# A three-layer GNN kernel: the label product on 128 partitions, the last map's weights in three pieces, and the signs, adjacency loads and last slots in another order

## The chip, the cores and the metric

The kernel runs on one core of one Trainium2 chip. The time is the device time of one execution in microseconds (us); of several runs the median is given. A difference of two kernels is told as a ratio with its interval where one was measured.

## What is computed

128 graphs of 64 nodes with 256 features; each graph has an adjacency matrix of 0 and 1. A three-layer graph attention network on the normalised input is added to the input, and then one more map, with a table of label vectors that is summed over every node's adjacency row:

```python
h = relu(layernorm(x))
x = x + L0_gnn(h, adj)          # three layers
h = relu(layernorm(x))
out = h + einsum('bni,doi->bno', h, weights)
out = out + take(bias, adj, axis=0).sum(axis=2)
x = x + out

# one layer of L0_gnn
scores = leaky_relu(si[:, :, None] + sj[:, None, :] + attn_b[l], 0.2)
attn = softmax(where(mask, scores, -inf))
h = layernorm(x + attn @ x) * g1 + beta1
ff = gelu(h @ W1[l] + b1[l]) @ W2[l] + b2[l]
x = layernorm(h + ff) * g2 + beta2
```

The label term works for 16 labels: for each node the kernel counts how many entries of its adjacency row reach each label.

## The kernel before, in words

The 8192 rows are 16 groups of 512 rows (eight graphs, R = 4 tiles of 128 rows). A group goes through three layers, so there are 48 units of work, and each unit has a slot j. The order of the units over the slots is written out by hand (`ORDER`, L62): from slot 18 to slot 41 the layers go 0, 1, 2 in turn, so that a group ends (layer 2) in every third slot; groups 0 to 3 end in slots 8, 10, 12 and 14, two apart, and the last four in slots 44 to 47, the last three of them one apart. `apart()` (L92) gives this distance, 3 at most.

The program of each engine is one loop over j from -3 to 50, with an order of its own in each pass, and all engines are tied by semaphores. In the pass of slot j it handles at once the unit `now` of slot j, `w` (j + 1), whose attention is mixed and normalised to h, `s` (j + 2), whose scores are made, `e` (j + 3), which enters, and those that went before: `v` (j - 1), `a2` (j - 2) and `a3` (j - 3). A pass has eight steps c, one for each 128 of the 1024 hidden columns.

TensorE (L995 on): at each step the first product of chunk c (L1011, six multiplications of 512 columns: f16 operands are split in high and low halves and multiplied in three terms), and the second product of chunk c - 3 (L1024, twelve of 256 columns). Between these stand the transposing of the probabilities at step 0 (L1046, L1049), the mixing with x at step 1 (L1066), the spreading of `diag` at step 2 (L1074), and for a group that has ended: at step 7 of the slot `a2` the count product (L1106: eight multiplications of `pick`, 48 columns, with `over`), and at steps 4 and 5 of the slot `a3` the last map (L1091, 24 multiplications) with the label product (L1093, four multiplications with `counts` and `lab_halves` on 48 partitions). Before L1091 TensorE waits until h of unit `w` is ready, since ps_a is shared.

ScalarE (L618 on): GELU of each chunk in place (L668), its f16 copy act_hi (L672), `pt` (L691), h (L660, L695) and its f16 copy h_hi (L701) at steps 3 and 4, the exponentials (L712), y's normalisation (L717) at step 5, x of an entering group (L648), the last norm (L731) with r_hi (L735), counts (L686), and the signs (L681): eight activations of 128x512 per group that compare the turned adjacency `adjt_in` with a label threshold and write `over`. `SIGNS` (L333) says by `apart()` at which (slot past the group's end, step) each of the eight is made. Signs stand behind GELU and act_hi of their step, and ahead of pt. At step 7 of slot 8 ScalarE also prepares the last map's weights (`prepare_last`, L633 to L639).

VectorE (L750 on): act_lo (L955) of each chunk one step later, dot products (L835) at steps 0 and 1, statistics (L808, L846, L853) and their sums (L815 to L818), y (L861), scores (L869 to L878), the softmax's sums (L901 to L905), h_lo (L887), r_lo (L897), the result (L921) at steps 6 and 7 of slot `a3`, and in slot 8 at step 7 its own `prepare_last` (L783 to L804): two sums of the map's weights (L789), differences of the label rows (L793, L797), and, when ScalarE has made its three copies, the low halves (L800, L803). First product c of TensorE needs act_lo of chunk c - 3, since ps_h has three buffers, and the second product needs act_lo of its own chunk.

GpSimd (L501 on): the pair `scale_and_shift` (L530: a power on 128x4 for rstd; L532: shift) for each norm, `hb` (L580, L592), the new x (L610, L614), `diag` (L547), and in the slot after a group's end x_again + beta (L563), four additions that stand ahead of the pair for h. In the slot `a2` the pair LN_LAST stands ahead of the pair LN_Y.

SyncE's queue (L393 on) issues all transfers: x, the adjacency, `x_again` (L470), `adjt_in` (L434: in the group's last slot where `apart()` is 3, otherwise one slot later, behind x_again; it waits until the signs of the group before are made), the transposes of h (L477, L479) and of r (L488, L490; all at L397), and the stores (L495). `rt` is one buffer: the transposes of a group wait until the map of the group before has read it. Results go through one buffer too, so the result of a group waits for the store of the one before.

## Time and profile before

| | |
|---|---|
| median of 3 runs | 1379.28 us (1376.39 to 1381.66) |
| profiled execution | 1377.0 us |
| its span, first to last instruction | 1374.9 us |
| mean granted TensorE clock | 0.99 |
| busy: TensorE, VectorE, ScalarE, GpSimd | 94%, 81%, 78%, 64% |
| TensorE multiplications | 8496 |
| of these L1011, L1024 | 2304, 4608 |
| slots 18 to 41 | eight times three slots of 24.1, 28.3 and 28.4 us |

Busy time counts an instruction from its start to its end; multiplications overlap, so their ends are modelled, and the spacing of their starts tells what one costs. "Idle before" is the time in which the engine stood still just ahead of an instruction, and what ended it; "issue" means that nothing in the profile did. Times in a timeline run from the start of the span. PEld is the weight load of TensorE.

### The profile page before, as it was taken

The numbers are of one execution on the slowest core, as the hardware profiler recorded it, in microseconds if no ns is written. First come the engines' busy times: TensorE is split into PE (matmuls) and PEld (weight loads), VectorE is DVE, ScalarE is ACT, GpSimd is POOL, SyncE is SP. The second block draws the span as 40 slices with busy tenths as digits, with TensorE's granted clock in tenths as the row PEclk, the third lists the DMA queues.
The fourth block names the chain that finished last, engine by engine and source line by source line (L and its number), as shares of the span: only waits on it lengthen the run. The fifth ranks groups of instructions, "written<-read, shape, count | busy, mean of one in ns | idle before, by whom it ended". The sixth has DMA issues, their size and how long they took to land.

```text
span 1374.9 us, 25089 instructions
## 1 busy us (share of the span) xinstructions
PE 1296.5 (94%) x8496; PEld 884.9 (64%) x8496; DVE 1111.4 (81%) x3218; ACT 1067.3 (78%) x1743; POOL 873.3 (64%) x1153
## 2 busy tenths in 40 slices
PE   5899999989989899999999999999999999999995
PEld 5576666656656566666666666766676666676663
DVE  6888888888878778888887888888888878878654
ACT  4767877877888777887888788778978877787875
POOL 2556766765666756676576657657765765576662
PEclk9999999999999999999999999999999999999998
DMA  8211211213133222131232213123220312121133
GB/s 272 39 47 31 36 47 32 52 40 70 36 62 68 60 55 51 24 81 32 55 66 54 51 17 89 31 55 78 58 55 16 62 39 31 32 39 32 40 86 98
DMA packets 177678, 76.27 MB, mean 55 GB/s; under 512 B 146128, under 2 KB 173840, under 8 KB 177552
## 3 DMA queue, kind: packets, MB, share of 16 engines
q1 hardware_dynamic: 177552, 74.69, 24.0%
q8 instruction: 67, 1.10, 0.3%
q14 instruction: 59, 0.48, 0.1%
HBM read 32.72 MB, written 8.39 MB: 30 GB/s over the span
## 4 chain that ended last, share of the span: by engine, by line
PE 38%; ACT 21%; DVE 16%; POOL 13%; issue 8%; DMA 2%; SPq 0%; ACTq 0%; POOLq 0%; DVEq 0%
PE ps_f L1024 14%; PE ps_h L1011 14%; DVE dots_junk L835 6%; ACT ps_h L668 4%; POOL hb L580 3%; DVE act_lo L955 3%; PE ps_a L1066 3%; PE ps_a L1091 3%; POOL rstd L530 3%; ACT y L717 3%; ACT h L695 2%; POOL hb L592 2%; ACT h L660 2%; ACT L668 2%; ACT L712 2%
## 5 line engine op out<-in xcount | busy, mean ns | idle before, releaser
L1011 PE MATMUL ps_h<-ht,w_hi 128*128 128x512 f16 x1536 | 459.3, 381 | 18.3 <-DVE act_lo L955 14.7
L1024 PE MATMUL ps_f<-w_hi,act_hi 128*128 128x256 f16 x1536 | 419.4, 273 | 3.9 <-DVE y L861 3.9
L1024 PE MATMUL ps_f<-w_lo,act_hi 128*128 128x256 f16 x1536 | 419.0, 273 | 0.0
L1024 PE MATMUL ps_f<-w_hi,act_lo 128*128 128x256 f16 x1536 | 418.9, 273 | 0.0
L668 ACT ACTIVATE ps_h<-ps_h,b_f 128x512 f32<-128x512 f32 x384 | 253.2, 659 | 198.3 <-PE ps_h L1011 196.0
L955 DVE SCALAR_TENSOR_TENSOR act_lo<-ps_h,act_hi 128x512 f16<-128x512 f32 x384 | 263.6, 687 | 135.9 <-ACT act_hi L672 131.7
L1011 PE MATMUL ps_h<-ht,w_lo 128*128 128x512 f16 x768 | 292.1, 380 | 0.0
L580 POOL TENSOR_TENSOR hb<-h,g_r 128x256 f32<-128x256 f32 x192 | 155.2, 840 | 190.3 <-ACT h L695 190.3
L530 POOL TENSOR_TENSOR rstd<-var,half 128x4 f32<-128x4 f32 x128 | 168.3, 1315 | 129.4 <-DVE neg_mean L818 129.4
L672 ACT ACTIVATE act_hi<-ps_h 128x512 f16<-128x512 f32 x384 | 229.7, 598 | 12.2
L1011 PEld LDWEIGHTS ps_h<-ht,w_hi 128*128 128x128 f16 x1536 | 146.9, 98 | 128.4 <-DVE act_lo L955 23.9
L1024 PEld LDWEIGHTS ps_f<-w_hi,act_hi 128*128 128x128 f16 x1536 | 150.4, 98 | 57.6 <-issue 15.6
L1024 PEld LDWEIGHTS ps_f<-w_lo,act_hi 128*128 128x128 f16 x1536 | 150.4, 98 | 46.7 <-issue 0.3
L1024 PEld LDWEIGHTS ps_f<-w_hi,act_lo 128*128 128x128 f16 x1536 | 150.4, 98 | 17.6
L592 POOL TENSOR_TENSOR hb<-hb,c_r 128x256 f32<-128x256 f32 x192 | 150.7, 815 | 0.2
L835 DVE CUSTOM_DVE_ANT_0 dots_junk<-xs,attn_r,attn_b_r 128x256 f32<-128x256 f32 x192 | 128.3, 668 | 11.4 <-POOL xs L614 9.3
L1011 PEld LDWEIGHTS ps_h<-ht,w_lo 128*128 128x128 f16 x768 | 75.4, 98 | 91.4 <-issue 1.4
L835 DVE CUSTOM_DVE_ANT_0 dots_junk<-xs,attn_r 128x256 f32<-128x256 f32 x192 | 120.5, 628 | 0.0
L614 POOL TENSOR_TENSOR xs<-xs,beta_r 128x256 f32<-128x256 f32 x128 | 100.2, 783 | 10.0
L1066 PE MATMUL ps_a<-xs,pt 128*128 128x256 f32 x384 | 95.6, 393 | 11.6 <-ACT pt L691 11.6
L717 ACT ACTIVATE y<-y,shift,rstd 128x256 f32<-128x256 f32 x192 | 99.5, 592 | 6.8 <-POOL shift L532 6.8
L610 POOL TENSOR_TENSOR xs<-y,g_r 128x256 f32<-128x256 f32 x128 | 103.8, 811 | 0.0
(99 smaller groups left out, 1931.1 us busy)
## 6 DMA issues: line engine op xcount, KB each, us to landing
x_in<-in_x SPq DMA_DIRECT2D x16, 512.0 KB, 4.9
stage<-in_x SPq DMA_DIRECT2D x16, 512.0 KB, 3.9
out<-stage SPq DMA_DIRECT2D x32, 256.0 KB, 2.2
stage<-in_w SPq DMA_DIRECT2D x6, 1024.0 KB, 8.4
adjt_in<-in_adj_t SPq DMA_DIRECT2D x32, 128.0 KB, 4.2
adj_in<-in_adj SPq DMA_DIRECT2D x16, 128.0 KB, 2.7
attn_r<-in_attn_w SPq DMA_DIRECT2D x1, 768.0 KB, 5.0
ht<-h_hi SPq DMA_TRANSPOSE x48, 3.0
```

The lines of the kernel that those rows point to most:

```text
L530: nc.gpsimd.tensor_tensor(rstd[:, ln, :], var[:, ln, :], half[:, :], ALU.pow).then_inc(done, 1)
L580: nc.gpsimd.tensor_tensor(hb[w.j % 2][:, r, :], h[:, r, :], g1_r[:, w.p, :], ALU.mult).then_inc(hg_ready, 1)
L592: nc.gpsimd.tensor_tensor(hb[w.j % 2][:, r, :], hb[w.j % 2][:, r, :], c1_r[:, w.p, :], ALU.add).then_inc(hb_ready, 1)
L610: nc.gpsimd.tensor_tensor(to[:, r, :], xn[:, r, :], g2_r[:, v.p, :], ALU.mult).then_inc(xg_ready, 1)
L668: nc.scalar.activation(held[:, :], held[:, :], ACT.Gelu, bias=b1_f[:, now.p, c:c + 1], scale=1.0 / (SA * SW)).then_inc(act_ready, 1)
L672: nc.scalar.activation(act_hi[:, c % RING, :], held[:, :], ACT.Copy, scale=SA).then_inc(act_hi_ready, 1)
L717: nc.scalar.activation(xn[:, r, :], y[:, r, :], ACT.Identity, bias=shift[:, LN_Y, r:r + 1], scale=rstd[:, LN_Y, r:r + 1]).then_inc(xn_read ...
L835: nc.vector.tensor_tensor_reduce(dots_junk[:, i, :], xs[X_OF[s.j]][:, r, :], attn_r[:, s.p, i, :], 1.0 / SA, attn_b_r[:, s.p:s.p + 1] if i ...
L955: nc.vector.scalar_tensor_tensor(out=act_lo[:, chunk % RING, :], in0=ps_h[(of.j * C + chunk) % HELD][:, :], scalar=SA, in1=act_hi[:, chunk ...
L1011: mm = nc.tensor.matmul(ps_h[(v.j * C + c) % HELD][:, :], a[:, v.p, k, c * P:(c + 1) * P], ht[v.j % 2][:, b, :, k, :], start=(k == 0 and n ...
L1024: mm = nc.tensor.matmul(ps_f[r // 2][:, r % 2, :], a[:, c % RING, r * P:(r + 1) * P], b[:, v.p, c, :], start=(c == 0 and r % 2 == 0 and n ...
L1066: mm = nc.tensor.matmul(ps_a[r // 2][:, r % 2, :], pt[:, r, :], xs[X_OF[w.j]][:, r, :], start=True, stop=True)
```

## The change

The label product's operands become 128 partitions high: `pick` gets 128 columns instead of 48, `counts` and `lab_halves` 128 rows, all zero beyond the 48 (lab_halves is cleared as before, over all of its rows). The preparing of the last map's weights is cut in three: VectorE's sums stay in slot 8 at step 7, ScalarE's copies go to slot 9, steps 1 (weights) and 2 (labels), and VectorE's low halves to slot 9, step 4. Signs wait for wl_steps instead of wl_ready. For groups two apart the adjacency load is issued in the group's last slot, and their signs are spread from (1,1) to (2,1); for groups three apart one sign moves from (1,7) to (1,2). Behind the last slot GpSimd makes LN_LAST after LN_Y; the last group's comparisons are made by VectorE as is_ge minus 0.5 (counts are then scaled by 2 SL), its transposes go to ht[0] and so no longer wait for the map before, and in that pass VectorE makes the results of the group before at step 7 behind r_lo, no longer at step 6.

```diff
@@ -143,7 +143,7 @@
         wl_lo = sb("wl_lo", [P, K, D], F16)
-        lab_halves = sb("lab_halves", [LO + LABELS, D], F16)
+        lab_halves = sb("lab_halves", [P, D], F16)
@@ -172,7 +172,8 @@
         thresholds = sb("thresholds", [P, LABELS // 2])
-        pick = sb("pick", [P, LABELS // 2, LO + LABELS], F16)
+        labels = sb("labels", [P, LABELS // 2])
+        pick = sb("pick", [P, LABELS // 2, P], F16)
@@ -219,7 +220,7 @@
         over = stage2[:, :, :].bitcast(F16).rearrange("p l (s d) -> p (l s d)", s=2).rearrange("p (l r) -> p l r", r=ROWS)
-        counts = sb("counts", [LO + LABELS, ROWS], F16)
+        counts = sb("counts", [P, ROWS], F16)
@@ -232,7 +233,7 @@
-        ps_counts = (ps_h[1][0:LO + LABELS, :], ps_a[0][0:LO + LABELS, :, :].rearrange("p s d -> p (s d)"))
+        ps_counts = (ps_h[1][:, :], ps_a[0][:, :, :].rearrange("p s d -> p (s d)"))
@@ -324,14 +325,15 @@
         over_ready = sem("over_ready")
+        over_last = sem("over_last")
         MASK_STEPS = 7
-        SIGNS = {3: {(0, 2): range(0, 2), (0, 6): range(2, 4), (0, 7): range(4, 5), (1, 6): range(5, 6), (1, 7): range(6, 7), (2, 1): range(7, 8)},
-                 2: {(1, 1): range(0, 2), (1, 2): range(2, 4), (1, 6): range(4, 6), (1, 7): range(6, 8)},
+        SIGNS = {3: {(0, 2): range(0, 2), (0, 6): range(2, 4), (0, 7): range(4, 5), (1, 2): range(5, 6), (1, 6): range(6, 7), (2, 1): range(7, 8)},
+                 2: {(1, 1): range(0, 1), (1, 2): range(1, 2), (1, 6): range(2, 4), (1, 7): range(4, 6), (2, 0): range(6, 7), (2, 1): range(7, 8)},
@@ -361,6 +363,10 @@
             return HALVES[1] if unit.j == U - 1 else ()
+
+        def turned_rows(g):
+
+            return ht[0] if g == G - 1 else rt
@@ -461,14 +467,14 @@
                     load_last_map()
-                if now.ends() and now.apart() == 3:
+                if now.ends() and now.apart() > 1:
                     sp.dma_start(x_again[:, :, :], x_g[n]).then_inc(x_again_loaded, 16)
-                if v.ends() and v.apart() < 3:
+                if v.ends() and v.apart() == 1:
@@ -479,15 +485,17 @@
                     g = a2.group()
-                    wait(sp, mapped, g * 2)
+                    wait(sp, mapped, min(g, G - 2) * 2)
+                    if g == G - 1:
+                        sp.wait_ge(hidden, U * C)
                         sp.wait_ge(r_hi_ready, g * 2 + done)
-                        turn(rt[:, 0, tiles, :, :], r_hi[:, tiles, :], rt_in[done - 1])
+                        turn(turned_rows(g)[:, 0, tiles, :, :], r_hi[:, tiles, :], rt_in[done - 1])
                         sp.wait_ge(r_lo_ready, g * 2 + done)
-                        turn(rt[:, 1, tiles, :, :], r_lo[:, tiles, :], rt_in[done - 1])
+                        turn(turned_rows(g)[:, 1, tiles, :, :], r_lo[:, tiles, :], rt_in[done - 1])
@@ -561,7 +569,7 @@
                         nc.gpsimd.tensor_tensor(x_again[:, r, :], x_again[:, r, :], beta2_r[:, L - 1, :], ALU.add).then_inc(x_again_ready, 1)
-                if a2.ends():
+                if a2.ends() and now.there():
@@ -581,6 +589,10 @@
                     scale_and_shift(LN_Y, y_rstd, v.done(2, 1))
+                if a2.ends() and not now.there():
+                    g = a2.group()
+                    pool.wait_ge(last_var, g * 2 + 2)
+                    scale_and_shift(LN_LAST, last_rstd, g * 2 + 1)
@@ -633,6 +645,7 @@
                 nc.scalar.activation(wl_hi[:, :, :], wl_eye[:, :, :], ACT.Copy, scale=SL).then_inc(wl_hi_ready, 1)
+            def prepare_labels():
@@ -671,11 +684,11 @@
                     for past, unit in enumerate((now, v, a2)):
-                        if not unit.ends() or (past, c) not in SIGNS[unit.apart()]:
+                        if not unit.ends() or unit.group() == G - 1 or (past, c) not in SIGNS[unit.apart()]:
                         act.wait_ge(adjt_loaded, g * 32 + 32)
-                        act.wait_ge(wl_ready, 2)
+                        act.wait_ge(wl_steps, 2)
@@ -683,7 +696,7 @@
                         act.wait_ge(counted, g + 1)
-                        nc.scalar.activation(counts[:, :], ps_counts[v.there()], ACT.Copy, scale=SL).then_inc(counts_ready, 1)
+                        nc.scalar.activation(counts[:, :], ps_counts[v.there()], ACT.Copy, scale=SL * 2 if g == G - 1 else SL).then_inc(counts_ready, 1)
@@ -742,8 +755,10 @@
                                 prepare_w2(W2_SLOTS[j - k], (k,))
-                    if c == 7 and j < TURN and j == LAST_MAP_SLOT:
+                    if c == 1 and j == LAST_MAP_SLOT + 1:
                         prepare_last()
+                    if c == 2 and j == LAST_MAP_SLOT + 1:
+                        prepare_labels()
@@ -756,6 +771,7 @@
                     nc.vector.memset(thresholds[rows, l:l + 1], 0.5 - label)
+                    nc.vector.memset(labels[rows, l:l + 1], float(label))
@@ -780,7 +796,7 @@
-            def prepare_last():
+            def sum_last():
@@ -795,6 +811,7 @@
                     nc.vector.tensor_tensor(lab_step[row, :], lab_f[row, :], lab_below[row, :], ALU.add).then_inc(lab_stepped, 1)
+            def prepare_last():
@@ -886,6 +903,11 @@
                                                        op0=ALU.mult, op1=ALU.subtract).then_inc(h_lo_ready, 1)
+                    if c == 5 and a2.ends() and a2.group() == G - 1:
+                        dve.wait_ge(adjt_loaded, G * 32)
+                        dve.wait_ge(counted, G - 1)
+                        for l in range(LABELS // 2):
+                            nc.vector.tensor_scalar(over[:, l, :], adjt_in[:, :], labels[:, l:l + 1], 0.5, ALU.is_ge, ALU.subtract).then_inc(over_last, 1)
@@ -912,7 +934,7 @@
                         nc.vector.tensor_scalar(off[n % OFFS][:, :, :], adj_f[:, :, :], 0.0, MASKED, ALU.is_le, ALU.mult).then_inc(off_ready, 1)
-                    for i in ((c - 6,) if now.there() and c >= 6 else range(2) if not now.there() and c == 6 else ()):
+                    for i in ((c - 6,) if now.there() and c >= 6 else range(2) if not now.there() and c == (6 if v.there() else 7) else ()):
@@ -988,7 +1010,9 @@
                         if j == LAST_MAP_SLOT:
-                            prepare_last()
+                            sum_last()
+                    if c == 4 and j == LAST_MAP_SLOT + 1:
+                        prepare_last()
@@ -1088,7 +1112,7 @@
                                 for k in range(K):
-                                    nc.tensor.matmul(ps_a[r // 2][:, r % 2, :], rt[:, a, r, k, :], b[:, k, :],
+                                    nc.tensor.matmul(ps_a[r // 2][:, r % 2, :], turned_rows(g)[:, a, r, k, :], b[:, k, :],
@@ -1100,7 +1124,7 @@
-                        pe.wait_ge(over_ready, (g + 1) * LABELS // 2)
+                        pe.wait_ge(over_last if g == G - 1 else over_ready, LABELS // 2 if g == G - 1 else (g + 1) * LABELS // 2)
```

## Rows read from the trace of the kernel before

**Rows 1.** The page, busy time, share of the span and instructions of each engine.
```profile
PE 1296.5 (94%) x8496; PEld 884.9 (64%) x8496; DVE 1111.4 (81%) x3218; ACT 1067.3 (78%) x1743; POOL 873.3 (64%) x1153
```
**Rows 2.** Busy time by stretch: slots 9, 11, 15, 24, 25, 26.
```profile
core 0: us, PE busy (x) PEld busy (x) DVE busy (x) ACT busy (x) POOL busy (x), PEclk, DMA share, GB/s
272.10:303.60 31.50, 26.71 (x165) 18.37 (x164) 24.81 (x65) 22.52 (x38) 19.60 (x26) 0.89 0.18 43
331.60:363.00 31.40, 28.19 (x193) 19.41 (x192) 25.94 (x73) 24.71 (x41) 23.65 (x32) 1.00 0.33 86
447.00:482.10 35.10, 29.82 (x194) 19.89 (x192) 25.78 (x73) 26.64 (x45) 25.92 (x35) 0.90 0.27 58
699.20:723.30 24.10, 24.10 (x165) 17.02 (x163) 18.95 (x56) 18.77 (x32) 16.51 (x23) 1.00 0.23 45
723.30:751.60 28.30, 26.80 (x173) 17.36 (x171) 23.34 (x69) 24.71 (x42) 18.23 (x24) 1.00 0.21 41
751.60:780.00 28.40, 28.17 (x193) 19.39 (x192) 25.28 (x73) 22.57 (x37) 19.46 (x27) 1.00 0.26 68
```
**Rows 3.** Timeline of TensorE: start, duration (us), line, operation, count.
```profile
767.44 0.38 PE L1091 MATMUL ps_a<-wl_hi,rt 128*128 128x256 f16 x2
767.75 0.28 PE L1093 MATMUL ps_a<-lab_halves,counts 48*128 48x256 f16 x1
767.97 0.39 PE L1091 MATMUL ps_a<-wl_hi,rt 128*128 128x256 f16 x2
```
**Rows 4.** Groups by form, weight loads: busy us, mean ns, idle before, releaser.
```profile
L1091 PEld LDWEIGHTS ps_a<-wl_hi,rt 128*128 128x128 f16 x256 | 21.8, 100 | 40.2 <-issue 19.6 <-DMA rt<-r_lo 11.8
...
L1106 PEld LDWEIGHTS ps_a<-stage,pick 128*48 128x48 f16 x112 | 10.4, 102 | 15.4 <-issue 5.9
L1093 PEld LDWEIGHTS ps_a<-lab_halves,counts 48*128 48x128 f16 x64 | 6.0, 93 | 14.5 <-issue 14.5
```
**Rows 5.** Timelines of ScalarE and VectorE, end of slot 8.
```profile
276.33 0.63 ACT L635 ACTIVATE wl_hi<-wl_eye 128x512 f16<-128x512 f32 x1 [1.54 <-DVE wl_eye L789]
279.37 0.41 ACT L639 ACTIVATE lab_halves<-lab_step 16x256 f16<-16x256 f32 x1 [2.40 <-DVE lab_step L797]
...
274.25 2.05 DVE L789 TENSOR_TENSOR wl_eye<-wl_eye,stage 128x512 f32<-128x512 f32 x2
...
278.06 1.27 DVE L797 TENSOR_TENSOR lab_step<-lab_f,lab_below 1x256 f32<-1x256 f32 x2
```
**Rows 6.** Waits of TensorE and ScalarE: us in total, times, longest.
```profile
PE ps_a L1091 <- ACT h L695: 13.0, 10, 5.3
PE ps_a L1066 <- ACT pt L691: 11.6, 13, 4.8
...
ACT stage L681 <- DMA adjt_in<-in_adj_t: 14.5, 4, 5.1
```
**Rows 7.** Timelines of GpSimd and ScalarE, slot 15.
```profile
461.64 0.37 POOL L532 TENSOR_TENSOR shift<-neg_mean,rstd 128x4 f32<-128x4 f32 x1
...
464.17 1.00 ACT L660 ACTIVATE h<-ps_a,shift,rstd 128x256 f32<-128x256 f32 x2
```
**Rows 8.** TensorE's waits in slots 25 and 26; timeline of ScalarE, slot 24.
```profile
PE ps_h L1011 <- DVE act_lo L955: 0.6, 1, 0.6
...
PE ps_a L1066 <- ACT pt L691: 0.4, 1, 0.4
...
714.38 0.67 ACT L668 ACTIVATE ps_h<-ps_h,b_f 128x512 f32<-128x512 f32 x1 [0.37 <-PE ps_h L1011]
```
**Rows 9.** Timeline of GpSimd behind the last slot.
```profile
1346.87 1.01 POOL L530 TENSOR_TENSOR rstd<-var,half 128x4 f32<-128x4 f32 x1
1347.95 0.20 POOL L532 TENSOR_TENSOR shift<-neg_mean,rstd 128x4 f32<-128x4 f32 x1
```
**Rows 10.** Group of VectorE by form.
```profile
L983 DVE TENSOR_SCALAR g_r<-g_r 128x512 f32<-128x512 f32 x1 | 0.4, 421 | 0.0
```
**Rows 11.** Timelines of SyncE's queue and VectorE at the end.
```profile
1366.90 1.27 SPq L397 DMA_TRANSPOSE rt<-r_lo  x1
...
1370.62 0.69 DVE L921 SCALAR_TENSOR_TENSOR stage<-ps_a,x 128x512 f32<-128x512 f32 x1 [5.68 <-DMA out<-stage]
```
**Rows 12.** Timeline of GpSimd at the start.
```profile
1.75 0.42 POOL L514 MEMSET pick<- 128x384 f16 x1
```

## The prediction

> **What bounds it now.** I read the page first. TensorE is busy 94% of the span [rows 1], the next engine 81%, so time saved on TensorE counts wherever it is not waiting, and time saved elsewhere counts only where TensorE waits for it. The table of busy time by slot [rows 2] comes next: a plain slot takes 24.1 us and TensorE is busy for all 24.1. The slot at 723.3 carries the count product and lasts 28.3 with 26.8 busy; the one at 751.6 carries the map of the last layer and the label product and lasts 28.4 with 28.17 busy. From slot 18 to slot 41 these three repeat eight times. Ahead of them stand the irregular slots: 31.5 us for slot 9 (272.1), 31.4 for slot 11 (331.6), 35.1 for slot 15 (447.0). In slots 9 and 15 the granted clock falls to 0.89 and 0.90: some 7 us in each at 1.2 GHz instead of 2.4. The end, after the last matmul of slot 47, is a chain of waits through GpSimd, ScalarE, VectorE and the transposes in which TensorE is mostly idle.
>
> **The label product.** The timeline of one map [rows 3] shows L1091 starting two multiplications at 767.44, that is at 767.44 and 767.55 at the spacing of 0.107 us that 256 columns take; the 48-row one of L1093 starts 0.21 after the second, and the next L1091 0.22 after it. So each label product costs about 0.21 more than its columns. The groups by form say the same: the weight load of L1093 has 14.5 us of idle time before 64 loads, put down to "issue", to nothing that it waited for, and that of L1106, the 48-column form, has 5.9 [rows 4]. With operands on 128 partitions and 128 columns all of these have the shape of their neighbours, whose spacing is 0.107. The Trainium skill, TensorEngine Tiling (Array Packing), "Key Properties", says that changing the tiling mode drains TensorE; by that rule the pause goes with the shape, and the trace agrees (0.21 and 0.22 at the two sides of L1093).
> Four per map is 4 x 0.21 + 0.04 = 0.88 us. It lies on the path in slots 11, 13, 15, 17 and in the eight repeats, where TensorE runs on without a wait from the map to the next slot: 12 x 0.88 = **-10.6 us**. The four last maps lie beside other chains and count below, or nothing. The eight multiplications of L1106 save about 0.3 us per group in the same way, but in the slot after, TensorE waits at L1091 for h, whose chain began before: that wait grows by the 0.3. I take 0; the other end is 12 x 0.3 = -3.6.
> More columns could load more slowly: 48 columns took 102 ns and 128 took 100 [rows 4], so 0. A multiplication of 512 columns covers 213 ns in any case.
> The page TensorE: Matmul & The Clock Gate of the Trainium skill, "LDWEIGHTS", has the load grow with the columns, which would make 128 columns 2.7 times 48; the two rows disagree with it.
>
> **The weights in three pieces.** In slot 8 ScalarE stands behind VectorE's sums, idle 1.54 and 2.40 us [rows 5], and the next slot's GELU and pt are late; TensorE then waits 4.8 us at L1066 [rows 6] and the clock falls. Slot 9 is 7.4 us over a plain one. After the change ScalarE does not wait there, its three activations (0.63 + 2 x 0.41) move to places in slot 9 where it has time, and VectorE's 1.1 us move to step 4. But the sums themselves, 5.1 us of VectorE from 274.25 to 279.33, stay in slot 8, and act_lo of its last chunk still stands behind them and four dot products (1.5): ready at 281.5, where TensorE would come at 280.1. The other dot products end at 283.1, so diag is late by 1.0, and y and the statistics behind them bring act_lo of step 2 to 292.4 where TensorE comes at 290.7. So 1.4 + 1.0 + 1.7 = 4.1 of the 7.4 stay: gain **-3.5** (0.2 given to a start of slot 10 that I worked out at 300.2 for 303.6), ends -1 and -7.4.
>
> **Adjacency and signs in the early groups.** ScalarE waited 14.5 us in four waits for adjt_in, and TensorE 13.0 us in ten waits for h at L1091 [rows 6]. Issued a slot earlier, the load has landed. But in these slots h needs GpSimd's shift too, which comes behind the four additions on x_again. In slot 15 the shift was ready at 462.0 and h began at 464.17 [rows 7] (one of three such pairs): 2.2 us come back, and about 1 more because the x_again load no longer shares the queue with adjt_in. In slots 11 and 13 the two were 0.4 and 0.5 apart: 0.8 and 1.1 with the load. Slot 15 also gets its clock back, 1.5 of the 7.1 us by which it exceeds its 28. Sum **-6.5**, ends -2 and -11 (all three waits). What is late next is that shift. Two signs of each early group now fall in the slot after; one (0.71) stands before slot 10's pt, where TensorE already waited (one of the thirteen waits of [rows 6]): **+0.6**. SyncE now waits at its load of slots 10, 12 and 14 for signs that end at step 1; behind it stand the transposes of h_hi, which is made at step 4, so nothing.
>
> **The sign moved in the repeats.** It leaves step 7, ahead of pt, for step 2, ahead of h. TensorE's wait for pt of 0.4 to 0.5 us shrinks, but a wait of 0.6 for act_lo follows it [rows 8], at the end of a run in which VectorE does not pause, so nothing comes back. At step 2 the 0.71 delays h; 0.37 of idle time at the next GELU [rows 8] takes part, and, as the sign displaces only some 0.62 (the next instruction starts before it ends), 0.25 us reach VectorE's run: 8 x 0.25 = **+2.0**, ends +2 and -4 (the pt wait gained).
>
> **The end.** GpSimd now computes LN_Y first; before, ScalarE's y waited for LN_LAST's pair of 1.01 and 0.2 as well [rows 9]: -1.2. The last eight signs of ScalarE become comparisons on VectorE. No such form is in the trace; 128x512 took 421 ns as a one-source operation [rows 10] and 690 with two inputs, one in PSUM [rows 11], so 3.4 to 5.5 us for eight; I take 0.6 each, as this input is no plain float. They start at 1355.1, after the last statistics, and end at 1359.9; the first half of r_hi is there at 1359.1. The last transposes no longer wait for the map before (ht[0] in place of rt) and r_lo no longer for results: four issues 1.25 apart end with one at 1362.8 where it was 1366.90 [rows 11]. The store behind it, for which VectorE waited until 1370.62 before it could write the last result, moves with it: -4.1, and 0.3 for the pauses that the last map loses. Together **-4.4** (the -1.2 is in it), ends 0 and -7.
>
> **The start.** The memset of pick grows from 384 to 1024 elements, 0.42 to about 1.0 us [rows 12], on the path: **+0.6**. The sixteen further memsets of VectorE fit in its idle time.
>
> Sum: 0.6 - 10.6 - 3.5 - 6.5 + 0.6 + 2.0 - 4.4 = -21.8 us. The profiled execution took 1377.0, so it becomes 1355.2; the median of the runs is 1379.3, and 1379.3 - 21.8 = **1357.5**.
>
> **Rivals.** (1) The label gain is absorbed like that of L1106: if the three repeating slots are set by the chain h to x to h rather than by TensorE, the 8 x 0.88 are lost and the time is 1364.5; against it stands the plain slot with no idle TensorE. Chance 0.12. (2) The early waits stay: the slots 9 to 15 give only the ends -1 and -2, time 1364.5; for it speaks that VectorE's sums and GpSimd's shift remain. 0.12. With both, 1371.5: 0.03. (3) More than forecast: the pt waits come back, L1106 counts and the early slots return fully, about -34: 1345. 0.12. (4) Weight loads of 128 columns take 2.7 x 102 = 272 ns, 59 over the 213 of their multiplication: 128 x 0.059 = +7.5, 1365. The rows speak against; 0.02. (5) Slower: the clock. It fell in slots 9 and 15, where TensorE idled 5 us, and not in slot 11, 3.4 over its 28. Were the signs, moved ahead of h, to lengthen the one wait of each repeat from 0.4 to the 5 us of slot 9, and the clock to fall as there, each repeat would cost that slot's 7.4 and the time would be 1357.5 + 8 x 7.4 = 1417; it ends slower from 2.7 us in each repeat on. Nothing in the trace is near that; 0.02. (6) The 48-row form isn't what pauses TensorE (the accumulation into one bank is): no 10.6, 1368; 0.04.
> The forecast itself has 0.53.
>
> **Numbers.** Range 1347 to 1368, which leaves out (5), the double case and half of (3). About 0.5%, 6.9 us, can be told from no change. Faster by more, under 1372.4: all but (5) and part of the double case and of (1) and (2) with a worse tail, 0.92; within 0.5% 0.05; slower 0.03.
>
> **What would show it.** Right: no "issue" idle time at the label product and spacing 0.107; slots at 28.4 become 27.5 and plain ones stay 24.1; the slot at 28.3 lasts the same or 0.2 more; slot 9 near 28 and slot 15 near 30.5 with the clock at 1.00; slot 11 still with 3 us of waiting for h; the last transpose 3.5 to 4.5 us nearer the last matmul of L1024 than now. Wrong: h waiting for ScalarE rather than GpSimd in slots 11 to 15, the slot with the count product growing by 0.9, or a third of the clock's drops remaining in the early slots.

## The result, and the profile after

The changed kernel takes 1355.91 us (median of 4 runs, 1354.97 to 1358.1); the kernel before, in runs on the same chip, 1379.74. The ratio is 0.9832, 95% interval 0.9809 to 0.9855. Its profiled execution took 1355.7 us with a span of 1353.6, so the spans differ by 21.3 us.

The page, busy time by engine (answers to [rows 1]):

```profile
PE 1278.9 (94%) x8496; PEld 890.7 (66%) x8496; DVE 1124.0 (83%) x3242; ACT 1058.9 (78%) x1735; POOL 877.0 (65%) x1153
```

TensorE has as many multiplications as before and is busy 17.6 us less. The stretches, slots 9, 10, 11, 15, 24, 25, 26 and 46 (all but slots 10 and 46 answer to [rows 2]):

```profile
core 0: us, PE busy (x) PEld busy (x) DVE busy (x) ACT busy (x) POOL busy (x), PEclk, DMA share, GB/s
272.90:300.70 27.80, 24.95 (x166) 16.78 (x165) 25.11 (x65) 20.92 (x36) 19.40 (x26) 1.00 0.17 39
300.70:329.10 28.40, 26.13 (x173) 17.57 (x171) 23.05 (x68) 25.07 (x43) 17.35 (x24) 1.00 0.23 44
329.10:361.00 31.90, 28.96 (x193) 20.55 (x192) 25.88 (x73) 23.72 (x40) 24.52 (x33) 0.95 0.29 75
...
442.80:472.60 29.80, 27.66 (x194) 19.65 (x193) 26.10 (x72) 25.54 (x44) 24.08 (x33) 1.00 0.24 61
686.90:711.00 24.10, 24.10 (x165) 17.00 (x164) 20.66 (x58) 19.23 (x33) 17.07 (x23) 1.00 0.19 45
711.00:739.00 28.00, 26.49 (x174) 17.55 (x173) 22.99 (x68) 24.13 (x41) 18.73 (x25) 1.00 0.22 40
739.00:766.80 27.80, 27.33 (x194) 19.75 (x192) 25.23 (x71) 22.37 (x38) 18.86 (x26) 1.00 0.28 71
1265.00:1295.50 30.50, 27.60 (x172) 17.64 (x170) 17.48 (x45) 21.75 (x38) 20.68 (x30) 0.94 0.27 62
```

Read the length and the granted clock against [rows 2]: slot 9 lost 3.7 and has its clock back, slot 15 lost 5.3 and has its clock back, the slot with the map (739.0) lost 0.6 and the one with the count product (711.0) 0.3, and the plain one is the same. Slot 11 did not get shorter: it is half a microsecond longer, with a clock of 0.95 where it was 1.00.

Groups by form (answers to [rows 4], [rows 10] and [rows 12]):

```profile
L1115 PEld LDWEIGHTS ps_a<-wl_hi,rt 128*128 128x128 f16 x240 | 23.2, 100 | 29.1 <-issue 15.3 <-DMA rt<-r_lo 7.9
...
L1130 PEld LDWEIGHTS ps_a<-stage,pick 128*128 128x128 f16 x112 | 11.4, 102 | 14.4 <-issue 2.1
L1117 PEld LDWEIGHTS ps_a<-lab_halves,counts 128*128 128x128 f16 x64 | 6.5, 101 | 0.9
...
L910 DVE TENSOR_SCALAR stage<-adjt_in,labels 128x512 f16<-128x512 int32 x8 | 3.2, 481 | 0.0
...
L522 POOL MEMSET pick<- 128x1024 f16 x1 | 1.0, 957 | 0.0
```

The label product's loads, which had 14.5 us of idle time before them, have 0.9, and none of it is "issue". The timeline of one map (answer to [rows 3]) has them at the spacing of their neighbours, 0.11 on either side where it was 0.21 and 0.22:

```profile
755.04 0.38 PE L1115 MATMUL ps_a<-wl_hi,rt 128*128 128x256 f16 x2
755.26 0.27 PE L1117 MATMUL ps_a<-lab_halves,counts 128*128 128x256 f16 x1
755.37 0.38 PE L1115 MATMUL ps_a<-wl_hi,rt 128*128 128x256 f16 x2
```

I cut both executions into slots, each from the start of its first L1011 multiplication (L1035 after) to that of the next slot, and set them beside the sum of the prediction (rounded by row, hence -21.7 for its -21.8):

| stretch | forecast, us | the two profiles, us |
|---|---|---|
| start (slot 9 begins at 272.1, then 272.9) | +0.6 | +0.8 |
| slot 9, the weights | -3.5 | -3.8 |
| slot 10, one sign more | +0.6 | +0.5 |
| slots 11, 13, 15: label 3 x 0.88, early groups 6.5 | -9.1 | -6.5 (+0.55, -1.73, -5.36) |
| slots 12, 14, 16 | 0 | -0.7 |
| slot 17 | -0.9 | -0.6 |
| slots 18 to 41: label 7.0, sign +2.0 | -5.0 | -7.8 |
| slots 42 to 46 | 0 | +1.4 |
| slot 47 and the end | -4.4 | -4.6 |
| sum | -21.7 | -21.3 |

The sum is within half a microsecond, but three rows are not: the early slots gave 2.6 less, the repeats 2.8 more, and slot 46 lost 1.5. That these cancel is luck. The row of the start says little: slot 9 begins anywhere from 271.6 to 273.2 in the eleven executions that have the longer memset of pick.

The timeline of slot 11 (GpSimd, VectorE, ScalarE):

```profile
336.83 0.62 POOL L555 TENSOR_TENSOR diag<-delta,s_ij 128x256 f32<-128x256 f32 x1 [1.12 <-DVE s_ij L852]
339.69 2.79 POOL L571 TENSOR_TENSOR stage<-stage,beta_r 128x256 f32<-128x256 f32 x4 [2.24 <-DMA stage<-in_x]
342.43 1.02 POOL L538 TENSOR_TENSOR rstd<-var,half 128x4 f32<-128x4 f32 x1
343.53 0.37 POOL L540 TENSOR_TENSOR shift<-neg_mean,rstd 128x4 f32<-128x4 f32 x1
...
340.36 0.16 DVE L835 TENSOR_SCALAR neg_mean<-mv 128x4 f32<-128x4 f32 x1
...
343.94 1.02 ACT L673 ACTIVATE h<-ps_a,shift,rstd 128x256 f32<-128x256 f32 x2 [3.38 <-POOL shift L540]
```

h is released by GpSimd's shift. In front of the pair for h stand the four additions on x_again (2.79), and in front of them 2.24 us in which GpSimd waits for x_again to land. VectorE's statistics, which the pair needs, end at 340.52, and the pair starts at 342.43: it is 1.9 late. So it is GpSimd's late pair that now holds TensorE at L1115. The view of waits shows what is left of TensorE's wait for h; in [rows 6] it was 13.0 us, 5.3 at the longest, and ScalarE's wait for adjt_in, 14.5 there, is gone.

```profile
PE ps_a L1115 <- ACT h L708: 9.6, 10, 2.9
```

### The profile page after: what moved, and what is told of

Read it like the earlier page. It is cut to its first block, busy times and chain, and to the rows that moved or that the text cites. A ratio compares the mean times of both kernels' runs of the same rounds, so it can differ in the third digit from the quotient of the medians.

```text
span 1353.6 us, 25112 instructions
## 1 busy us (share of the span) xinstructions
PE 1278.9 (94%) x8496; PEld 890.7 (66%) x8496; DVE 1124.0 (83%) x3242; ACT 1058.9 (78%) x1735; POOL 877.0 (65%) x1153
## 4 chain that ended last, share of the span: by engine, by line
PE 36%; ACT 22%; DVE 17%; POOL 13%; issue 8%; DMA 2%; SPq 1%; ACTq 0%; DVEq 0%; POOLq 0%
PE ps_f L1048 13%; PE ps_h L1035 13%; DVE dots_junk L852 6%; ACT ps_h L681 5%; DVE act_lo L977 4%; POOL hb L588 4%; PE ps_a L1090 3%; POOL rstd L538 3%; ACT y L730 3%; PE ps_a L1115 3%; ACT h L708 2%; ACT h L673 2%; POOL hb L604 2%; ACT act_hi L685 2%; DVE stats L870 2%
## 5 line engine op out<-in xcount | busy, mean ns | idle before, releaser
L1035 PE MATMUL ps_h<-ht,w_hi 128*128 128x512 f16 x1536 | 459.3, 381 | 20.7 <-DVE act_lo L977 17.0
L1035 PE MATMUL ps_h<-ht,w_lo 128*128 128x512 f16 x768 | 292.3, 381 | 0.0
L1035 PEld LDWEIGHTS ps_h<-ht,w_hi 128*128 128x128 f16 x1536 | 146.9, 98 | 131.5 <-DVE act_lo L977 26.8
L1035 PEld LDWEIGHTS ps_h<-ht,w_lo 128*128 128x128 f16 x768 | 75.3, 98 | 91.3 <-issue 1.1
L852 DVE CUSTOM_DVE_ANT_0 dots_junk<-xs,attn_r,attn_b_r 128x256 f32<-128x256 f32 x192 | 122.6, 638 | 12.1 <-POOL xs L626 9.9
L852 DVE CUSTOM_DVE_ANT_0 dots_junk<-xs,attn_r 128x256 f32<-128x256 f32 x192 | 124.0, 646 | 0.0
```

Source lines behind the costliest of these rows:

```text
L852: nc.vector.tensor_tensor_reduce(dots_junk[:, i, :], xs[X_OF[s.j]][:, r, :], attn_r[:, s.p, i, :], 1.0 / SA, attn_b_r[:, s.p:s.p + 1] if i ...
L1035: mm = nc.tensor.matmul(ps_h[(v.j * C + c) % HELD][:, :], a[:, v.p, k, c * P:(c + 1) * P], ht[v.j % 2][:, b, :, k, :], start=(k == 0 and n ...
```

## Experiments

Medians are in us. "Before" is the kernel before, "changed" the changed one, and each ratio is to runs of the kernel before on the same chip.

**1. The label shapes alone (b_labels).**

```diff
-lab_halves = sb("lab_halves", [LO + LABELS, D], F16)
+lab_halves = sb("lab_halves", [P, D], F16)
-pick = sb("pick", [P, LABELS // 2, LO + LABELS], F16)
+pick = sb("pick", [P, LABELS // 2, P], F16)
-counts = sb("counts", [LO + LABELS, ROWS], F16)
+counts = sb("counts", [P, ROWS], F16)
-ps_counts = (ps_h[1][0:LO + LABELS, :], ...
+ps_counts = (ps_h[1][:, :], ...
```

> The kernel before with only the shapes of the label product changed: pick with 128 columns, counts, lab_halves and the counts' PSUM tile with 128 rows. My theory: the pauses of the 48-row form go (0.88 us in each of the 12 maps on the path) and those of the 48-column form save 0.3 in each count slot; the longer memset of pick costs 0.6. Against the kernel before: -10 us if the 0.3 per group is absorbed, -13 if it counts; repeats' map slots 28.4 become 27.5, the label product's weight loads show no issue idle. Rival (the repeats are set by the chain h, x, h): -3 us or less, with the 0.88 found again as a longer wait for h or act_lo. Rival (the 48-row form isn't what pauses): within 1 us of the kernel before.

Measured: 1369.13, ratio 0.9933 (0.9917 to 0.9949). Slots 25 and 26 of its profile:

```profile
725.20:753.40 28.20, 26.64 (x174) 17.56 (x172) 23.00 (x68) 24.84 (x43) 18.93 (x25) 1.00 0.22 41
753.40:781.10 27.70, 27.24 (x193) 19.66 (x191) 25.17 (x71) 22.26 (x37) 18.77 (x26) 1.00 0.27 70
```

**2. The rows of the label product alone (b_label_rows)**, with the 48 columns of pick kept.

```diff
-lab_halves = sb("lab_halves", [LO + LABELS, D], F16)
+lab_halves = sb("lab_halves", [P, D], F16)
-counts = sb("counts", [LO + LABELS, ROWS], F16)
+counts = sb("counts", [P, ROWS], F16)
+            nc.gpsimd.memset(counts[:, :], 0.0)
-nc.scalar.activation(counts[:, :], ps_counts[v.there()], ...
+nc.scalar.activation(counts[0:LO + LABELS, :], ps_counts[v.there()], ...
```

> The kernel before with only lab_halves and counts on 128 rows; pick keeps its 48 columns, and ScalarE writes 48 rows of counts. This leaves the pause at the count product and takes that at the label product alone. My theory: 12 x 0.88 less about 0.1 for the memset, -10.5 us; the count product's slot stays at 28.3. If the map's slot gains because the count product does (the 48 columns), this run would give 0 to -3 and the run with all the shapes -10 to -13.

Measured: 1368.53, ratio 0.9925 (0.9911 to 0.9938). Slots 25 and 26, and groups of weight loads:

```profile
720.60:748.70 28.10, 26.87 (x174) 17.46 (x173) 23.19 (x69) 24.74 (x42) 18.83 (x25) 1.00 0.22 42
748.70:776.20 27.50, 27.29 (x194) 19.69 (x191) 24.74 (x71) 22.06 (x37) 18.57 (x26) 1.00 0.27 69
```

```profile
L1107 PEld LDWEIGHTS ps_a<-stage,pick 128*48 128x48 f16 x112 | 10.4, 102 | 15.4 <-issue 5.9
L1094 PEld LDWEIGHTS ps_a<-lab_halves,counts 128*128 128x128 f16 x64 | 6.7, 104 | 1.1
```

The rows alone take 0.85 to 0.87 from every map slot of the repeats (28.40 to 27.53; slots 35 and 38 start from 28.22), and the whole kernel is 0.75%, 10.3 us, under the one before. The 48-column form keeps its 5.9 us of issue. Doing away with it too, as in experiment 1, shortens the count slot by 0.24, but in six of the eight repeats the map slot then gives only 0.62, because TensorE's wait for h there is longer by as much (0.5 for 0.2): a cycle of three slots gives some 0.85 with the columns and 0.88 without. (Slot 25 of b_label_rows, shown above, is an exception; its other undisturbed count slots last 28.3 as before.) So the pause goes with the 48 rows, and the columns' gain is absorbed in six repeats, as the prediction had it. It is not absorbed everywhere: slots 10, 12, 14 and 16 and the cycles of slots 34 and 37, whose map slots have no such wait to lengthen, keep some 0.2 each. By the Trainium skill, TensorEngine Tiling (Array Packing), "Key Properties", another tiling mode has to drain TensorE; the measurement agrees, and gives some 0.22 per multiplication of 48 rows here (0.85 to 0.87 in four). The loads of pick took 98 ns (b_labels) and 102 (changed) at 128 columns and 102 at 48: the time did not grow with the columns.

**3. The sign of the repeats alone (b_sign3)**, in the kernel before.

```diff
- 3: {..., (0, 7): range(4, 5), (1, 6): range(5, 6), (1, 7): range(6, 7), (2, 1): range(7, 8)}
+ 3: {..., (0, 7): range(4, 5), (1, 2): range(5, 6), (1, 6): range(6, 7), (2, 1): range(7, 8)}
```

> The kernel before with only one sign of groups three apart moved from (1,7) to (1,2). My sum had +2.0 us for it: 0.25 in each of eight repeats, since the sign delays h. Rival: TensorE's wait for pt (0.4 to 0.5 in each repeat) goes and nothing takes its place, -4 us. Third: the two cancel, within 1 us.

Measured: 1378.24, ratio 0.9997 (0.9987 to 1.0006). **4. The same undone in the changed kernel (a_sign3_back).**

> The changed kernel with the sign of groups three apart back at (1,7). If the move costs by delaying h, as my sum had it, the time falls by 2 us, with the wait for h in the repeats' map slot back to 0.4 from 0.63. If the move helps because the pt wait is gone, the count slot grows by up to 0.2 and the time by 1 to 2 us. The same move alone in the kernel before gave 0.15 in each count slot and nothing in the map slot, so I lean to the second: +1.

Measured: 1358.09, ratio 0.9850 (0.9834 to 0.9866), an interval that overlaps that of the changed kernel. The slots tell more than the medians. With the sign moved, the count slot of the kernel before goes from 28.33 to between 28.16 and 28.19 in six of the eight repeats, and undoing it in the changed kernel takes it in the same six from 27.98 to between 28.10 and 28.17; slots 34 and 40 move by 0.16 at most, both ways, and the plain and the map slots not at all. Waits of TensorE in slot 25 of b_sign3:

```profile
PE ps_f L1024 <- DVE y L861: 0.8, 1, 0.8
PE ps_h L1011 <- DVE act_lo L955: 0.6, 1, 0.6
```

In the kernel before these were 0.5 for y, 0.6 for act_lo and 0.4 for pt. The wait for pt is gone, and 0.3 of it comes back as a longer wait for y. The 0.71 us sign ahead of h in the plain slot fills ScalarE's 0.37 of idle time there and goes no further. So the move gives some 0.14 in six repeats, 0.7 to 0.9 us in all, where the prediction had it cost 2.0.

**5. The adjacency load late again (a_load_back)**, in the changed kernel.

```diff
-                if now.ends() and now.apart() > 1:
+                if now.ends() and now.apart() > 2:
                     load_turned(now.group())
...
-                if v.ends() and v.apart() == 1:
+                if v.ends() and v.apart() < 3:
                     load_turned(v.group())
```

`load_turned` issues the load of `adjt_in`; these two conditions are what the change moved, and x_again's load, which stands between them, is issued in the slot after a group's end in both kernels.

> The changed kernel with the adjacency load of groups two apart issued one slot later again, behind x_again, the signs left where they are now. Theory: in slots 11, 13 and 15 ScalarE again waits for adjt_in, h is late by up to 5 us, and slot 15 is long with the clock down for some 7 us: +4 to +9 us against the changed kernel. Rival: GpSimd's shift sets h anyway and the load's place matters little: +0 to +2.

Measured: 1359.67, ratio 0.9861 (0.9845 to 0.9877), which just meets the changed kernel's interval: +3.8, just under the theory's range. Slots 11, 13 and 15:

```profile
327.90:359.90 32.00, 28.92 (x193) 20.52 (x191) 25.86 (x73) 23.66 (x40) 24.47 (x33) 0.95 0.31 82
387.50:416.80 29.30, 27.31 (x194) 19.71 (x192) 23.62 (x65) 22.79 (x38) 21.36 (x30) 1.00 0.32 85
442.70:475.80 33.10, 29.18 (x194) 20.45 (x192) 25.83 (x74) 25.58 (x44) 25.78 (x35) 0.95 0.25 62
```

Slot 11 does not care when the load comes (+0.15), slot 13 loses 1.0, and slot 15 3.3 with part of its clock: TensorE's wait for h there goes from 1.6 to 3.9. How much of the 3.3 is the clock is open, since slot 15 also took 31.5 at 0.95 in a_signs_back, which edits nothing there.

**6. GpSimd's additions behind h's pair (a_xagain_later)**, in the changed kernel.

```diff
-                if v.ends():
-                    ... four additions on x_again ...
                 if a2.ends() and now.there():
                     ... LN_LAST pair ...
                 if w.there():
                     pool.wait_ge(u_var, w.done(2, 2))
                     scale_and_shift(LN_U, u_rstd, w.done(2, 1))
+                if v.ends():
+                    ... four additions on x_again ...
```

> The changed kernel with GpSimd's four additions on x_again placed behind the pair that makes h's rstd and shift. Theory: in the slots after a group's end h waits for GpSimd's shift, which stands behind the landing of x_again and these additions (2.8 us). Then the waits of TensorE for h in slots 11, 13 and 15 (3.1, 1.2, 1.8) and 45, 46 shrink to under 0.5, slot 11 has its clock back, and the time falls by 6 to 10 us. Rival: h is late by its own chain (statistics behind pt and the dot products), and the waits lose under 1 us each: 0 to -2. Risk: hb and xs of the same slot come 2.8 us later and the second product or the next slot's dot products wait: 0 to +3.

Measured: 1344.71 (1343.62 to 1345.36), ratio 0.9752 (0.9738 to 0.9767): 11.2 us less than the changed kernel, a little over the theory's range. Timelines of GpSimd and ScalarE in slot 11, then slots 11, 13, 15, 45 and 46:

```profile
338.55 1.02 POOL L538 TENSOR_TENSOR rstd<-var,half 128x4 f32<-128x4 f32 x1 [2.61 <-DVE neg_mean L835]
339.65 0.20 POOL L540 TENSOR_TENSOR shift<-neg_mean,rstd 128x4 f32<-128x4 f32 x1
339.80 3.27 POOL L579 TENSOR_TENSOR stage<-stage,beta_r 128x256 f32<-128x256 f32 x4
...
339.88 1.02 ACT L673 ACTIVATE h<-ps_a,shift,rstd 128x256 f32<-128x256 f32 x2 [0.81 <-POOL shift L540]
```

```profile
327.60:355.30 27.70, 27.33 (x193) 19.73 (x192) 25.24 (x71) 23.41 (x40) 23.26 (x31) 1.00 0.33 86
382.80:410.00 27.20, 27.20 (x193) 19.82 (x192) 23.65 (x63) 22.51 (x38) 21.18 (x30) 1.00 0.28 71
435.90:464.60 28.70, 27.54 (x194) 19.60 (x193) 25.64 (x72) 25.51 (x44) 24.53 (x33) 1.00 0.25 63
1231.60:1257.50 25.90, 24.50 (x165) 16.85 (x163) 21.32 (x57) 21.54 (x36) 19.31 (x28) 1.00 0.20 42
1257.50:1283.40 25.90, 25.58 (x171) 17.39 (x170) 15.86 (x43) 20.39 (x36) 18.03 (x26) 1.00 0.32 69
```

The shift ends 12.3 us into the slot (339.85) where it ended 14.8 into it (343.90), and now waits for nothing but the statistics. Slot 11 falls from 31.9 to 27.7 with its clock at 1.00, slots 13 and 15 by 1.1 to 1.2 each, slot 46 from 30.5 to 25.9 (it takes 28.8 in a_sign3_back, where its clock did not fall, so 2.9 of the 4.6 do not hang on the clock); slot 45 grows by 0.5. TensorE's waits for h shrink to 0.4 in slot 11 and to nothing that the view lists in slot 13, but 1.2 is left in slot 15, where the theory had under 0.5: there the pair now waits for VectorE's statistics, so h's own chain, the rival, sets what remains. The risk showed too, and is small: the plain slot of the repeats takes 24.21 for 24.11, and the count slot 27.89 for 27.98, so the repeats stay as they were. The additions had been queued ahead of the pair on an engine that works in order; the Trainium skill, TensorE: Matmul & The Clock Gate, "Architectural detail: the array is 16× 32×32, not 1× 128×128", says of the queues: "GPSIMD is per-Q7 strict FIFO", that is, first in, first out. The trace agrees: in the changed kernel the pair's input was there at 340.52, and the pair started at 342.43, behind the additions, which had waited for a transfer that the pair does not need.

**7. The same with the sign back (a_xagain_sign3).** The edits of 6 and 4 together.

> The same, with the sign of groups three apart back at (1,7) as well. If the sign's place and the additions' place are independent, this stands to the kernel with the additions later as the sign's undoing alone stands to the changed kernel (about +1). If the sign helps only while GpSimd is late, it is 0 or -1.

Measured: 1346.21, ratio 0.9762 (0.9747 to 0.9776); the count slot of the repeats takes 28.0 for 27.9. By the slots the sign's place is worth as much with GpSimd early as with GpSimd late; the medians differ by 1.5, with intervals that overlap.

**8. Both gates (a_load_xagain).** The edits of 5 and 6 together.

> The changed kernel with two edits: GpSimd's four additions on x_again behind h's pair, and the adjacency load of groups two apart issued one slot later again. With the load early, the additions' move gave 11 us; with the additions early, the load's place is worth 4. Theory: h in slots 11, 13 and 15 needs both gates, ScalarE's signs (the load) and GpSimd's shift (the additions); with the load late again ScalarE waits up to 5 us for adjt_in ahead of h, the waits of TensorE for h come back in slots 13 and 15, while slots 45 and 46 keep their gain: +6 us or more over the kernel with the additions later alone, some 1351. Rival: the load was late only because x_again's landing held things up; then the two edits overlap and this gives 1345 to 1347.

Measured: 1355.58, ratio 0.9824 (0.9810 to 0.9839), 10.9 more than with the additions later alone; the theory had the sign of it and named 6 or more, with 1351. The four medians:

| | load early | load late |
|---|---|---|
| additions ahead of the pair | 1355.91 | 1359.67 |
| additions behind it | 1344.71 | 1355.58 |

ScalarE in slot 11 and the length of slot 15 with both edits:

```profile
341.45 0.72 ACT L694 ACTIVATE stage<-adjt_in,thresholds 128x512 f16<-128x512 int32 x1 [5.11 <-DMA adjt_in<-in_adj_t]
```

```profile
442.60:477.00 34.40, 30.27 (x193) 20.86 (x191) 25.91 (x74) 25.55 (x44) 26.28 (x35) 0.90 0.25 60
```

By these totals either edit alone is worth about 4, the second one on top 11. But the totals mix two places, and by the slots of the four profiles the additions alone are worth little where the load matters:

| us in slots 11, 13 and 15 / in slots 45 and 46 | load early | load late |
|---|---|---|
| additions ahead of the pair | 90.0 / 55.9 | 94.5 / 57.8 |
| additions behind it | 83.5 / 51.8 | 93.7 / 51.8 |

In slots 11, 13 and 15 the load alone gives 4.5, the additions alone 0.7, and the two together 11.0: h stands behind two gates, ScalarE's signs and GpSimd's shift, and the later one decides. In slots 45 and 46, where the load is not edited, there is no such pair of gates, and the additions' move gives 4 to 6 with the load early or late (the 57.8 hold 1.2 of a late landing, told in the last section). Each number is one execution, with the clock that it had. Slot 46 keeps its gain here (25.9); what is lost lies in slots 11 (3.4), 13 (1.0) and 15 (5.8), and 1.7 in slot 10, whose clock fell in this execution.

**9. The weights in one piece again (a_weights_back).** In the changed kernel, ScalarE's copies at step 7 of slot 8 and VectorE's low halves right behind its sums.

```diff
-                    if c == 1 and j == LAST_MAP_SLOT + 1:
-                        prepare_last()
-                    if c == 2 and j == LAST_MAP_SLOT + 1:
-                        prepare_labels()
+                    if c == 7 and j == LAST_MAP_SLOT:
+                        prepare_last()
+                        prepare_labels()
...
                             sum_last()
-                    if c == 4 and j == LAST_MAP_SLOT + 1:
-                        prepare_last()
+                            prepare_last()
```

> The changed kernel with all of the last map's weights prepared at step 7 of slot 8 again. My sum had 3.5 us for the three pieces and the two traces show 3.8 in slot 9: +3.5 to +4.5, TensorE's wait for pt near 4.8 back in slot 9 and the clock at half speed for some time there. Rival: since in other runs of the kernel before slot 9 lasted 30.5, with the clock down for half as long, the undoing costs 2.8.

Measured: 1359.24, ratio 0.9864 (0.9839 to 0.9889), +3.3. Slot 9:

```profile
271.60:302.40 30.80, 26.03 (x165) 18.07 (x164) 24.94 (x65) 21.25 (x36) 19.79 (x27) 0.94 0.15 35
```

Slot 9 loses 3.1, less than the theory's 3.5 and near the rival's 2.8. The interval of the whole kernel overlaps that of the changed one, so the slot carries the reading. [rows 2] show a clock of 0.89 in this slot; with the preparation in one piece the slot took 30.5 to 30.8 in three executions (this one, b_label_rows, b_sign3) and 31.5 and 32.1 in two (before, b_labels), by how far the clock fell. The profiled execution of the kernel before was one of the longer.

**10 to 12. Three parts of the end, each undone in the changed kernel.** (a_signs_back: the last group's comparisons are ScalarE's signs again, counts scaled by SL. a_rt_back: its transposes go to rt and wait for the map before. a_lny_back: LN_LAST ahead of LN_Y behind the last slot.)

```diff
-  if not unit.ends() or unit.group() == G - 1 or (past, c) not in ...      (a_signs_back)
+  if not unit.ends() or (past, c) not in ...
   ... VectorE's comparisons out, TensorE waits for over_ready, scale=SL ...
-            return ht[0] if g == G - 1 else rt                             (a_rt_back)
+            return rt
-                    wait(sp, mapped, min(g, G - 2) * 2)
+                    wait(sp, mapped, g * 2)
-                if a2.ends() and now.there():                              (a_lny_back)
+                if a2.ends():
   ... and the second LN_LAST pair, behind LN_Y, out ...
```

> The changed kernel with the last group's eight comparisons back on ScalarE as signs. ScalarE's last norm begins at 1340.07 in the profile of the changed kernel, and eight signs and the counts before it would end at 1340.5: theory: +0.4 us, the comparisons' move is worth almost nothing beside the wait for GpSimd's last pair and the transposes. Rival, the comparisons' move carries the tail's gain: +2.5 or more.

> The changed kernel with the last group's transposes into rt again, behind the map of the group before. That map ends at 1342.6 and the transposes now start at 1341.90: +0.8 to +1.2 us. Rival: the transposes' buffer carries the tail's gain: +2.5.

> The changed kernel with GpSimd's LN_LAST pair ahead of LN_Y behind the last slot again, as before the change. y's normalisation and all behind it wait for both pairs: +1.2 us in my sum. In the trace LN_Y's input is there 0.8 us after GpSimd is free, so the other pair partly fits ahead: +0.4 to +0.8.

Measured: 1357.47, 1358.73 and 1359.12, ratios 0.9838 (0.9820 to 0.9856), 0.9843 (0.9825 to 0.9861) and 0.9848 (0.9828 to 0.9867). The intervals overlap that of the changed kernel, and the medians hold other slots' clocks too, so the reading is the time from VectorE's first y of slot 47 to the issue of the last transpose. In the changed kernel, GpSimd, VectorE, ScalarE and SyncE's queue:

```profile
1324.69 1.29 DVE L878 SCALAR_TENSOR_TENSOR y<-ps_f,hb 128x512 f32<-128x512 f32 x2 [2.40 <-PE ps_f L1048]
...
1328.18 1.02 POOL L538 TENSOR_TENSOR rstd<-var,half 128x4 f32<-128x4 f32 x1 [0.81 <-DVE neg_mean L835]
...
1340.07 1.09 ACT L744 ACTIVATE stage<-x,shift,rstd 128x256 f32<-128x256 f32 x2 [4.70 <-DMA rt<-r_lo]
...
1341.90 1.20 SPq L403 DMA_TRANSPOSE ht<-r_hi  x1
...
1345.77 1.27 SPq L403 DMA_TRANSPOSE ht<-r_lo  x1
```

The last issue comes 21.08 after y. With the signs back:

```profile
1328.35 1.29 DVE L878 SCALAR_TENSOR_TENSOR y<-ps_f,hb 128x512 f32<-128x512 f32 x2 [2.40 <-PE ps_f L1048]
...
1343.83 1.08 ACT L744 ACTIVATE stage<-x,shift,rstd 128x256 f32<-128x256 f32 x2
...
1349.52 1.27 SPq L403 DMA_TRANSPOSE ht<-r_lo  x1
```

21.17, so +0.1: ScalarE's last norm begins 15.5 behind y for 15.4, because in the changed kernel ScalarE stands idle for 4.7 us until the transposes of the group before are done. With rt back, 21.87 (1328.15 to 1350.02), +0.8; with LN_LAST first again, 21.49 (1324.67 to 1346.16), +0.4. In the kernel before it was 24.45 (1342.45 to [rows 11]). The three undone one at a time add up to 1.3 of the 3.4. What the other 2.1 are is not shown. One part of the end, VectorE's results of the group before at step 7 behind r_lo, was never undone, nor were two parts at once. And the stretch varies with nothing in it edited. It takes 24.45, 24.85, 24.28 and 23.69 in the four executions that have the old end (before, b_labels, b_label_rows, b_sign3). With the whole new end it takes 21.05 to 21.08 in five of seven, and 22.01 and 21.93 in a_sign3_back and a_weights_back. In those two x_again lands some 1.8 us later, and the four additions stand ahead of GpSimd's pair here as in slot 11: they start 30.9 us into the slot for 29.1, and the pair 0.9 to 1.0 later. In the kernel before they start 30.7 us into the slot, so half a microsecond of the 3.4 is this landing. The three that were undone have it early (29.2), so their 0.1, 0.8 and 0.4 hold.

The label shapes do not shorten this stretch in b_labels. What they give to the end lies ahead of it: y begins 30.25 us into slot 47 in the kernel before, 29.41 in b_label_rows and 29.20 in b_labels and the changed kernel. That is 0.84 for the map that slot 47 holds, as in any other map slot, and 0.2 for its count product.

## Why the prediction came out as it did

The time was forecast at 1357.5 and is 1355.9, in the range. The steps:

- **The label product** is right in mechanism and size where TensorE has no wait: 0.85 to 0.87 per map for 0.88. The 10.3 us of experiment 2 beside the 10.6 are in part luck: they hold 1.2 of slot 47 and the end that the 10.6 leaves out, and in slots 11 and 13 of that profile the gain is hidden, as the clock fell there. The absorption of L1106's gain held in six of the eight repeats. The step that failed is "The four last maps lie beside other chains": the map of slot 47 lies on TensorE's path and gives 0.84, with 0.2 for the count product, where the sum had 0.3 for all of the end.
- **The weights**: 3.1 to 3.8 by slot 9 and 3.3 by the medians, for 3.5. TensorE's leftover waits in slot 9 are for act_lo and diag, as named.
- **The early groups**: "what is late next is that shift" is what happened, and experiments 6 and 8 show it. The gain of slot 11 was the step that failed: 1.7 were forecast for it (0.9 label, 0.8 load), and it became half a microsecond longer. TensorE's wait for h went from 3.2 to 2.9, not down by the 0.8, and the clock, 1.00 in [rows 2], was at 0.95. In all three profiles of the kernel before with one edit (b_labels, b_label_rows, b_sign3) slot 11 also took 32.1 to 33.6 with the clock down in it, so the profiled execution of before was the fortunate one of four, and a term that rests on its 31.4 was too optimistic. Slots 13 and 15 gave 7.1 for 7.5.
- **The sign moved in the repeats** went the other way: +2.0 forecast, -0.7 to -0.9 found. The failed step is "0.25 us reach VectorE's run"; the delay ended in the idle time before the next GELU, and of the pt wait only a part came back elsewhere. That the repeats gave 2.8 more than forecast made up for slot 11 by luck.
- **Slot 46** was not in the sum. TensorE waits there for 2.9 us in all, in the kernel before for 2.8, but in the changed kernel the clock fell to 0.94 and the slot took 1.5 more. It fell in five of the seven executions that have the other edits and the additions in their old place, and in none of the four of the kernel before and experiments 1 to 3. That points to the change, and with which part it goes is open (it did not fall in experiments 4 and 9).
- **The end**: 3.4 by the last transpose for 4.1, half a microsecond of it by the chance of a landing. The 4.6 with the whole of slot 47 are near the 4.4 by luck, since they hold the 1.05 ahead of y. The comparisons took 0.4 each by their spacing (3.25 us for the eight) for the 0.6 assumed, and it did not matter: their move is worth 0.1. LN_Y first is worth 0.4 for the 1.2, since GpSimd has 0.8 idle there before its input comes.
- **The signs it named**: slot 9 near 28, slot 11 still with 3 us of waiting, and the spacing of 0.107 came as written. The slots at 28.4 became 27.8 and not 27.5, since TensorE waits longer for h in them by what L1106 saves, as the prediction's own text has it. The slot at 28.3 lost 0.35, of which 0.13 is the sign, where it was to stay or grow.

Of the rivals, (1) and (6) fall with experiments 1 and 2, (4) with the 102 ns, (5) with experiment 3. Rival (2) is half true: slot 11 alone stayed. Rival (3) named 1345, with the early slots fully back. Experiment 6 takes 1344.7, but that is not its mechanism: 4.6 of the 11.2 come from slot 46, which it did not have.

## What to carry to other kernels

When a wait has two gates on different engines, an edit that opens one is worth little until the other is opened: in slots 11, 13 and 15 4.5 and 0.7 us alone, 11.0 together. A sum over the whole kernel can hide this, as it did here (4 and 4 alone), so read such a pair slot by slot. Look at what stands queued ahead of the late instruction on an engine that works in order, and move what nobody needs soon behind it; here that one move of four additions gave 11.2 us beside the 23.8 of the whole change, and the kernel with both, 1344.71, is the best found. A pad of zeros that gives a small product the shape of its neighbours is worth its idle rows if the product stands between theirs (0.22 us for each multiplication of 48 rows here).

## What the hardware showed unexpectedly

One profiled execution does not show the clock of a slot that is near the edge. Slot 11 was at 1.00 in one of four executions of the kernel before and its one-edit relatives and fell in the others, with TensorE's longest wait in it between 3.1 and 3.4 us each time; slot 10 had a wait of 2.3 us for pt in the changed kernel and took 28.5 us, and 30.0 to 30.1 in four other executions (a_sign3_back, a_xagain_sign3, a_load_xagain, a_rt_back) in which the clock fell there. What tips it is not settled.

The landing of one transfer comes early or late from execution to execution. In slot 45 x_again is issued 5.8 us into the slot each time, but GpSimd waits 0.7 us for it in seven of the eleven executions that have the additions ahead of the pair, and 2.4 to 2.5 in four (a_load_back, a_weights_back, a_signs_back, a_rt_back); the slot takes 25.4 us in the seven and 26.6 to 26.8 in the four. In the changed kernel and in a_load_back:

```profile
1249.15 2.78 POOL L571 TENSOR_TENSOR stage<-stage,beta_r 128x256 f32<-128x256 f32 x4 [0.68 <-DMA stage<-in_x]
```

```profile
1253.69 2.79 POOL L571 TENSOR_TENSOR stage<-stage,beta_r 128x256 f32<-128x256 f32 x4 [2.40 <-DMA stage<-in_x]
```

None of the four edits touches this slot, so 1.2 us in a time of these kernels hang on it. With the additions behind the pair the slot takes 25.9 to 26.0 in all three executions.

And GpSimd's last pair took 1.19 and 0.29 us beside VectorE's comparisons, where it took 1.02 and 0.20 with ScalarE doing them (the first operation of each, in the changed kernel and in a_signs_back):

```profile
1337.69 1.19 POOL L538 TENSOR_TENSOR rstd<-var,half 128x4 f32<-128x4 f32 x1 [3.69 <-DVE neg_mean L835]
```

```profile
1341.36 1.02 POOL L538 TENSOR_TENSOR rstd<-var,half 128x4 f32<-128x4 f32 x1 [3.69 <-DVE neg_mean L835]
```
